# When the next pair's layer 0 runs in a fused LoRA and expert kernel: two steps behind its LoRA products instead of five

**Trace summary.** One profiled execution on the slowest core, in us unless ns is written; L12 is line 12 of the kernel. 1 busy time (PEld: TensorE's weight loads), 2 busy tenths in 40 slices (PEclk: granted clock), 3 DMA queues, 4 the chain that ended last, 5 costly groups with the idle time before them and its releaser, 6 DMA issues.

```text
span 425.3 us, 9101 instructions
## 1 busy us (share of the span) xinstructions
PE 419.4 (99%) x3646; PEld 417.1 (98%) x3646; DVE 282.7 (66%) x371; ACT 229.7 (54%) x302; POOL 4.9 (1%) x9
## 2 busy tenths in 40 slices
PE   8899999999999999999999999999999999999997
PEld 7899999999999999999999999999999999999997
DVE  6899584886667577466667847568565766655653
ACT  5686473575556445365455745356545455554541
POOL 3100000000000000000000000000000000000000
PEclk9999999999999999999999999999999999999999
DMA  5875551374534443244544424423434543333001
GB/s 152 321 244 178 187 186 48 138 271 149 190 124 150 149 149 87 71 141 149 190 148 140 145 74 149 148 77 82 151 140 149 197 143 95 137 119 104 2 2 49
DMA packets 14358, 58.79 MB, mean 138 GB/s; under 512 B 1392, under 2 KB 4208, under 8 KB 14320
## 3 DMA queue, kind: packets, MB, share of 16 engines
q1 hardware_dynamic: 14320, 58.24, 40.4%
HBM read 56.14 MB, written 2.10 MB: 137 GB/s over the span
## 4 chain that ended last, share of the span: by engine, by line
PE 99%; DVE 0%; issue 0%; POOL 0%; POOLq 0%
PE gate_ps L557 10%; PE gate_ps L558 10%; PE up_ps L558 10%; PE gate_ps L559 10%; PE up_ps L559 10%; PE up_ps L557 10%; PE out_ps L558 9%; PE out_ps L559 9%; PE out_ps L557 9%; PE l_ps L557 3%; PE l_ps L558 3%; PE l_ps L559 3%; PE out_ps L685 2%; DVE x L436 0%; DVE x_lo L403 0%
## 5 line engine op out<-in xcount | busy, mean ns | idle before, releaser
L403 DVE TENSOR_TENSOR w_lo<-w_raw,w_hi 128x1536 fp32r<-128x1536 f32 x64 | 112.2, 1753 | 4.8 <-ACT w_hi L305 4.7
L312 ACT ACTIVATE gelu<-gate_ps 128x512 f32<-128x512 f32 x96 | 57.1, 595 | 96.1 <-PE gate_ps L559 96.1
L305 ACT ACTIVATE w_hi<-w_raw 128x1536 fp32r<-128x1536 f32 x64 | 94.9, 1483 | 0.0
L324 ACT ACTIVATE hid_hi<-hid 128x512 fp32r<-128x512 f32 x96 | 60.6, 632 | 61.7 <-DVE hid L486 42.2
L489 DVE SCALAR_TENSOR_TENSOR hid<-gelu,route_w,up_ps 128x512 f32<-128x512 f32 x64 | 47.7, 745 | 68.8 <-PE up_ps L559 43.6
L403 DVE TENSOR_TENSOR hid_lo<-hid,hid_hi 128x512 fp32r<-128x512 f32 x96 | 65.9, 687 | 19.0 <-ACT hid_hi L324 19.0
L557 PE MATMUL gate_ps<-x_hi,w_lo 128*128 128x256 f32 x256 | 71.1, 278 | 0.0
L559 PE MATMUL gate_ps<-x_hi,w_hi 128*128 128x256 f32 x256 | 71.0, 277 | 0.0
L558 PE MATMUL gate_ps<-x_lo,w_hi 128*128 128x256 f32 x256 | 71.0, 277 | 0.0
L557 PE MATMUL up_ps<-x_hi,w_lo 128*128 128x256 f32 x256 | 71.0, 277 | 0.0
L558 PE MATMUL up_ps<-x_lo,w_hi 128*128 128x256 f32 x256 | 71.0, 277 | 0.0
(11 more groups left out here) (92 smaller groups left out, 874.2 us busy)
## 6 DMA issues: line engine op xcount, KB each, us to landing
w_raw<-experts SPq DMA_DIRECT2D x64, 768.0 KB, 4.5
s_raw<-shared SPq DMA_DIRECT2D x8, 384.0 KB, 3.6
x_in<-x SPq DMA_DIRECT2D x4, 512.0 KB, 4.7
outT<-y SPq DMA_DIRECT2D x7, 256.0 KB, 2.7
small_in<-small SPq DMA_DIRECT2D x1, 293.0 KB, 2.9
base<-base_wT SPq DMA_DIRECT2D x1, 256.0 KB, 4.8
outT<-y SPq DMA_DIRECT2D x2, 128.0 KB, 2.0
```

Of the source, the lines that this page charges most:

```text
L305: nc.scalar.activation(w_hi[:, r % SPLIT, :], w_raw[:, r % RAW, :], ACT.Copy).then_inc(w_hi_done, 1)
L312: nc.scalar.activation(gelu[:, s % 2, :], gate_ps[s % 2][:], ACT.Gelu_apprx_tanh) \
L324: nc.scalar.activation(hid_hi[:, s % HB, :], hid[:, s % 2, :], ACT.Copy).then_inc(hid_hi_done, 1)
L403: return nc.vector.tensor_tensor(out, value, hi.bitcast(F32), ALU.subtract)
```

**Old kernel.**

| what | value |
|---|---|
| time, median of 3 | 427.54 us |
| the profiled execution: its time, its span | 427.07 us, 425.3 us |
| TensorE matmuls busy | 419.4 us (99%), 3646 |
| VectorE busy | 282.7 us (66%), 371 |
| ScalarE busy | 229.7 us (54%), 302 |
| granted TensorE clock | 1.0 of full speed |
| chain that ended last | TensorE 99% |

**Computes.**

```python
# x (8, 256, 256), cond_8 (8, 8)
# layer 0: W_base (256, 256), As (8, 16, 256), Bs (8, 256, 16)
out  = einsum('btc,oc->bto', x, W_base) + b_base
h    = einsum('btc,erc->bter', x, As)
lora = einsum('bter,eor,be->bto', h, Bs, cond_8)
x = x + out + lora * 2.0
# layer 1: 8 experts and one shared MLP, 256 -> 1024 -> 256
mlp(x, g, u, d) = (gelu(x @ g) * (x @ u)) @ d
x = x + sum over the 2 chosen experts of w_e * mlp(x, expert e) + mlp(x, shared)
```

**Patch.** Layer 0's products of the next pair move from step 11 to step 8, and x1 with its parts from steps 13 and 14 to 10 and 11. W0 moves from steps 8 and 9 to step 6, where both items are now handled in the same step: VectorE adds the base for both, and then makes both low parts; ScalarE makes both high parts. The LoRA products stay at step 6.

```diff
-    X_STEP, LORA_STEP, W_STEP, L0_STEP, X1_STEP = 3, 6, 8, 11, 13
+    X_STEP, LORA_STEP, W_STEP, L0_STEP, X1_STEP = 3, 6, 6, 8, 10
...
 # scalar
-                            if s == W_STEP + i:
+                            if s == W_STEP:
                                 w0_part(it + 1, i)
...
 # vector
                     if not last:
+                        if s == W_STEP:
+                            for i in range(ITEMS):
+                                w0_make(it + 1, i)
+                            for i in range(ITEMS):
+                                w0_part(it + 1, i)
                         for i in range(ITEMS):
                             if s == X_STEP + i:
                                 mixed_b_make(it + 1, i)
                                 mixed_b_part(it + 1, i)
                                 x_part(it + 1, i)
-                            if s == W_STEP + i:
-                                w0_make(it + 1, i)
-                                w0_part(it + 1, i)
                             if s == X1_STEP + i:
```

**After the run.** The edit hardly moved the run time (-0.28%).

| | before | after |
|---|---|---|
| time, median of 10 | 427.56 us | 426.55 us |
| range | 427.19 to 428.65 | 425.95 to 427.11 |
| the profiled execution: time, span | 427.07, 425.3 us | 426.36, 424.6 us |

The ratio of the two sets of runs is 0.9972, 95% interval 0.9962 to 0.9981: the kernel is faster by 1.2 us (0.8 to 1.6); the medians differ by 1.0 us.

The account below looks back on a forecast made before the run. The prediction took TensorE, busy 419.4 us of a 425.3 us span, to bound the kernel wherever the change acts. Its terms summed to 0 us on TensorE, plus scatter, giving 427.5 us, range 426.8 to 428.3.

Parts of the forecast that it names:

- ScalarE's two copies: W0's high parts, ending near the gelu of 147.19: delay it by 0.1 to 0.2 us, hidden by hid's wait.
- the sum is 0 us on TensorE: Whole kernel: no matmul added or removed, slack remains, layer 0 and x1 meet the same work; 0 us plus scatter.

**Why the prediction was wrong.**

- **What was right.** The forecast said that TensorE would meet no new wait, that W0 would be ready about 148.0 us in the second pair, and that the `hid` of the step behind the LoRA products would not be delayed. The trace after has W0 ready at 148.1 us, the same 1.59 us from gelu to `hid`, and no wait of TensorE outside the start-up. One detail missed without cost: ScalarE's two copies were to delay the gelu by 0.1 to 0.2 us, and it starts 3.05 us after the first LoRA matmul in both traces.
- **What failed.** The step "the sum is 0 us on TensorE". It took the time of a matmul as the same wherever it stands, with one price for all, 419.4/3646 = 0.115 us. In fact the matmuls of this stream start every 113.3 ns in some stretches and every 117.8 ns in others, two cadences at the same granted clock, and 0.115 is their mixture, with the start-up in it. The slow cadence holds from the LoRA products of the next pair to its layer 0 products. The change takes three of the five steps out of that stretch: 3 steps x 36 matmuls x 4.45 ns = 0.48 us in each of three pairs, 1.44 us in all, against 1.2 us measured (0.8 to 1.6).
- **The main cause, shown.** The gain is the shorter slow stretch: 72 matmuls at 117.8 ns between the LoRA and the layer 0 products of a pair where there were 180, and 113.3 ns for the rest. With the whole block three steps later, so that layer 0 stood at step 11 as before but two steps behind LoRA, the kernel took 426.51 us, as fast as the change (426.55): it is the distance, not the place. With layer 0 eleven steps behind LoRA it took 430.97 us, with no new wait, and 396 slow matmuls a pair. With LoRA's operands moved to other bytes of the partition and the order of before untouched, the slow stretch vanished from the second and third pair, and the kernel took 425.81 us against 427.32 for the kernel before beside it. With layer 0's operands moved as well, so that all matmuls have theirs at the same places as the experts', it took 424.2 to 424.5 us in three executions and 440.6 and 440.9 in two; the traced one of the two was at the slow cadence from the start-up to the end.
- **What could have been seen.** The forecast used the gelu of step 7, at 147.19 us, to mark the end of that step's gate products. The next gelu, at 151.43, is 4.24 us away; the two ahead of the LoRA products, at 137.54 and 141.62, are 4.08 us apart, with the same 36 matmuls in each. The change shortens exactly the stretch in which steps are 4% longer. Also, the layer 0 and LoRA matmuls lasted 280 to 283 ns in the median where the experts' lasted 276 or 277.
- **The range.** From 426.8 to 428.3 it allowed for scatter. Part of that scatter fits this effect: in the traces the start-up leaves the first pair at one or the other cadence. With the block three steps later, where 300 matmuls lie between the start-up and the first LoRA products, the times fall into two groups 1.6 us apart; 300 x 4.45 ns are 1.3 us of it.
- **Not run alone.** The change also makes W0 of both items in one step. No run had that by itself, but the traces leave nothing for it: from the LoRA products issued inside the first pair to the end of the span it is 384.1 us before and 382.7 after, and the shorter slow stretch is 1.44 us.
- **Open.** Why an operand's place sets the cadence. Modulo 256 bytes of a partition, the experts' weights start at 32 and their moving columns at 224, LoRA's both at 224 before. In the kernels in which LoRA's matmuls stopped switching the cadence, they had the experts' 32 and 224, and so both their places and their distance of 192; no run parts the two.

**What to carry to other kernels.**

Where an engine is busy 99% of the time and no wait is listed, do not price its work by the mean: count its instructions in equal windows, or take the spacing of the same step at several places, before calling a move free. If TensorE's matmuls have two spacings, try to give all tiles that it reads side by side (the moving columns of one matmul, the weights of the next) the same places modulo 256 bytes, products at the seams included; here that was worth 3 us of 427. If all are made equal, check that the start-up ends at the good cadence, since nothing then corrected it: here it was 424.3 us or 440.8 us.

**What the runs showed of the hardware.**

- A stream of matmuls of 128x128 weights and 256 fp32r columns, each with a weight load of its own, has two stable cadences at full granted clock, 113.3 and 117.8 ns. The fast one held for 1428 matmuls on end in the kernel after, the slow one for over 3500 where all operands were at the experts' places. The Trainium skill, "TensorE: Matmul & The Clock Gate", section "Wait — 56ns, not 53.3ns?", puts the spacing of back-to-back matmuls at N ÷ 2.4 GHz plus about 2.5 ns, which gives an estimate of 109.2 ns for 256 columns; both traced cadences lie above it, and the measurement decides.
- Which cadence holds depends on history. Outside the start-up, LoRA products with a distance of 0 between weights and moving columns (modulo 256 bytes) left the slow one behind them each time, entered from either. Layer 0 products with a distance of 160 left the fast one, entered from either. With the experts' distance of 192 inside the LoRA products and at both borders to the experts' products nothing flipped. With 192 inside but not at the borders the cadence still flipped there. That 256 bytes is the right modulus, and that the distance counts and not the places, are assumptions that these runs agree with; no others were tried.
- The Trainium skill, "SBUF — State Buffer", section "Who interferes with whom", has TensorE's two read ports, one for the moving operand and one for the weights, as independent. With LoRA's weights set 64 bytes further on, modulo 256, and the moving columns left at their place, its 12 matmuls went from 119.7 to 113.3 ns each in the second and third pair. So the spacing depends on where the operands lie. That the two reads hold each other up would explain it; no run shows that.
- The start-up, with its waits and gaps, lands at either cadence from one execution to the next: the traced executions of before and after differ in it. By the times it was three fast to two slow where all operands were at the experts' places, and six to six with the block three steps later.
